# One piece of a causal filter as diagonal matmuls, and the gated expert biases as one fp16 pass

**Trace summary.** How to read it: one execution, slowest core, us unless ns; L and a number is a source line. 1 busy time by engine, 2 the same in 40 slices (tenths; PEclk the granted TensorE clock), 3 DMA queues, 4 the chain that set the end, 5 groups by cost and what they waited for, 6 DMA issues and landing times. The chain is left out here.

```text
span 2443.4 us, 49445 instructions
## 1 busy us (share of the span) xinstructions
PE 2167.6 (89%) x15501; PEld 1026.0 (42%) x15501; DVE 1805.8 (74%) x5650; ACT 1285.6 (53%) x2651; POOL 645.4 (26%) x700
## 2 busy tenths in 40 slices
PE   5466799859999984999999999999999985999998
PEld 4455557625555541233333333333333332555554
DVE  6899436567888865877777777777777736888875
ACT  6655245323333321777777777777777762333332
POOL 3433112113334332221111222221121101343433
PEclk8788899979999995999999999999999996999999
DMA  7000000020000001111111111111111101000000
GB/s 214 1 0 0 0 1 1 30 107 0 0 0 0 0 2 40 45 42 38 45 42 46 46 45 44 41 42 39 45 41 46 46 2 36 26 17 26 17 26 26
DMA packets 87015, 77.22 MB, mean 32 GB/s; under 512 B 32446, under 2 KB 77214, under 8 KB 86190
## 3 DMA queue, kind: packets, MB, share of 16 engines
q1 hardware_dynamic: 86838, 75.00, 10.3%
HBM read 49.21 MB, written 25.73 MB: 31 GB/s over the span
## 5 line engine op out<-in xcount | busy, mean ns | idle before, releaser
L1307 DVE CUSTOM_DVE_ANT_0 b_biased<-b_s_ps,b_bias_tab 128x512 bf16<-128x512 f32 x1024 | 666.0, 688 | 212.8 <-PE b_s_ps L1439 190.9
L1211 ACT ACTIVATE b_probsT<-b_t_ps,b_s_unscale 128x512 f32<-128x512 f32 x1024 | 646.1, 683 | 244.5 <-PE b_t_ps L1459 238.5
L1725 ACT ACTIVATE part_f<-experts__f,gscaled_f 128x256 f32<-128x256 f32 x512 | 214.6, 470 | 447.1 <-PE experts__f L1953 447.1
L1953 PE MATMUL experts__f<-w_hi_f,xT_hi_f 128*128 128x512 f16 x1024 | 391.1, 382 | 0.0
L1953 PE MATMUL experts__f<-w_lo_f,xT_hi_f 128*128 128x512 f16 x1024 | 391.1, 382 | 0.0
L1953 PE MATMUL experts__f<-w_hi_f,xT_lo_f 128*128 128x512 f16 x1024 | 390.9, 382 | 0.0
L1680 POOL TENSOR_TENSOR pair_f<-part_f 128x512 f32<-128x512 f32 x128 | 168.0, 1313 | 453.7 <-ACT part_f L1725 453.7
L1476 PE MATMUL b_o_ps<-b_probsT,b_v_sb 128*32 128x512 f32 x2048 | 272.8, 604 | 15.8 <-DVE b_o_tok L1338 13.7
L1150 POOL TENSOR_TENSOR b_parts<-b_xn,b_zero 128x512 f16<-128x512 f32 x64 | 67.1, 1049 | 819.1 <-ACT b_xn L1195 660.6
L1832 DVE SCALAR_TENSOR_TENSOR acc_f<-experts__f,gscaled_f,acc_f 128x256 f32<-128x256 f32 x384 | 185.8, 484 | 103.3 <-PE experts__f L1953 91.7
L1439 PE MATMUL b_s_ps<-b_k_stacks,b_q_stacks 48*128 48x512 f16 x1024 | 203.0, 393 | 32.6 <-DMA b_k_stacks<-b_probsT 22.0
(11 more groups left out here) (203 smaller groups left out, 3305.1 us busy)
## 6 DMA issues: line engine op xcount, KB each, us to landing
b_q_stacks<-b_q_parts SPq DMA_DIRECT2D x384, 32.0 KB, 1.8
b_k_stacks<-b_k_parts SPq DMA_DIRECT2D x384, 32.0 KB, 1.8
xres<-in_x_dram SPq DMA_DIRECT2D x16, 512.0 KB, 4.2
b_q_parts<-b_parts SPq DMA_DIRECT2D x32, 256.0 KB, 2.0
b_k_parts<-b_parts SPq DMA_DIRECT2D x32, 256.0 KB, 2.0
out_dram<-xres SPq DMA_DIRECT2D x16, 512.0 KB, 2.9
b_bias_tab<-b_ext SPq DMA_DIRECT2D x1, 4352.0 KB, 13.9
w_f<-in_few_dram SPq DMA_DIRECT2D x2, 2048.0 KB
```

The lines of the kernel that those rows point to most:

```text
L1211: act.activation(probsT[:, kt, 2 * hp + e, :], bank(t_ps, e, t)[:, :], ACT.Exp, scale=s_unscale[:, 0:1]).then_inc(exp_done, 1)
L1307: dve.tensor_tensor_reduce(out=biased[:, t % 2, e, :], in0=bank(s_ps, e, t)[:, :], in1=bias_tab[:, window * S:(window + 1) * S], scale=1.0 ...
L1725: act.activation(part[:, j % 2, e - 4, :], main[n][:, h * D:(h + 1) * D], ACT.Copy, scale=gscaled[:, par, j, e:e + 1]).then_inc(scalar_fre ...
L1953: ins = pe.matmul(main[n][:, :], xs[:, par, j, k, :], ws[:, k, n * 512:(n + 1) * 512], start=(m == 0), stop=(m == 3 * KD - 1))
```

**Timings so far.**

| what | value |
|---|---|
| profiled execution | 2445.14 us, span 2443.4 us |
| TensorE, VectorE, ScalarE, GpSimd busy over the span | 89%, 74%, 53%, 26% |
| filter stage, 210 to 240 us: TensorE, VectorE, ScalarE busy | 21.72, 29.48, 14.96 us of 30; granted clock 0.87 |
| first expert layer, 600 to 700 us: the same | 100.00, 80.08, 33.55 us of 100; granted clock 1.00 |
| second expert layer, 2200 to 2300 us: the same | 100.00, 81.32, 33.81 us of 100; granted clock 1.00 |
| VectorE waiting for the bias loads at the start of both expert layers | 13.7 us, 2 times |

**Computes.**

```python
x = x + spectral(layernorm(x))          # rfft in chunks of 64; low bins: attention, high bins: causal_conv
x = x + ffn(layernorm(x))
x = x + attention(layernorm(x))         # 16 heads, relative bias
x = x + ffn(layernorm(x))               # x: 16 x 512 x 256, float32

def causal_conv(x, dw, pw):             # for the real and the imaginary part of the high bins
    y = depthwise_conv(left_pad(x, 6), dw)      # 7 taps, one filter for each of 256 channels
    return pw @ gelu(y)                         # then gated, and transformed back

def ffn(x):                             # 8 experts, 256 -> 256, the top 2 of them kept
    logits = x @ gate_w.T + gate_b
    g = softmax(where(is_top2(logits), logits, -inf))
    return sum_e(g[e] * (x @ expert_w[e] + expert_b[e]))
```

**Patch.** In the filter stage the third piece (second half of the channels, real part) leaves ScalarE's first taps and VectorE's steps. TensorE makes it with seven fp32 matmuls that accumulate in PSUM, each with a diagonal matrix of one tap; VectorE builds the seven matrices at the start. TensorE makes the piece of batch i+1 ahead of the mixing of batch i, and Gelu reads it from PSUM.

In the expert layer gates and biases are split into a high and a low fp16 part. Each tile has 32 rows: high gates, low gates, high gates and zeros, against high biases twice, low biases and zeros. One fp16 matmul over these 32 rows takes the place of the fp32 matmul over 128 rows. The biases are loaded three times for each of the four tiles of a group (12 loads for 4), scaled and split at the start, and the last addition also undoes the scale.

```diff
 # filter stage
-        NV = NP_ - 1
+        NV = NP_ - 2
+        N_PE, N_POOL = NP_ - 2, NP_ - 1
+        ON_ACT = [n for n in range(NP_) if n != N_PE]
 # VectorE
+                k, r = PIECES[N_PE]
+                for t in range(TAPS):
+                    dve.tensor_scalar(diagonal[:, t, :], ident[:, :], taps[:, r, k, t:t + 1], None, ALU.mult
+                                      ).then_inc(diagonal_ready, 1)
 # ScalarE
-                        for n in range(NP_):
+                        for n in ON_ACT:
                             need(act, act_done, (i - 1) * NP_ + n + 1)
                             first_tap(i + 1, 1 - par, n)
...
+                            elif n == N_PE:
+                                act.wait_ge(convolved, i + 1)
...
-                            act.activation(act_f[:, k, lo:hi], filt[:, par, k, lo:hi], ACT.Gelu).then_inc(act_done, 1)
+                            src = conv_ps[par][:, 0:hi - lo] if n == N_PE else filt[:, par, k, lo:hi]
+                            act.activation(act_f[:, k, lo:hi], src, ACT.Gelu).then_inc(act_done, 1)
 # TensorE
+                def convolve(b, par):
+                    need(pe, act_done, b * NP_ + (N_PE + 1 - 2 * NP_))
+                    for t in range(TAPS):
+                        src, acc, tap = piece(b, par, N_PE, t)
+                        k, r = PIECES[N_PE]
+                        lo, hi = columns(r)
+                        ins = pe.matmul(conv_ps[par][:, 0:hi - lo], diagonal[:, t, :], src, start=(t == 0), stop=(t == TAPS - 1))
+                    ins.then_inc(convolved, 1)
+                pe.wait_ge(diagonal_ready, TAPS)
+                convolve(0, 0)
                 def slot(i, at, par):
+                    if at is None or at + 1 < B:
+                        convolve(i + 1, 1 - par)
                     if exists(at, 0):
                         pe.wait_ge(act_done, i * NP_ + NP_)

 # expert layer: loads
                 for j in range(TG):
-                    sp.dma_start(eb_rows[E * j:E * (j + 1), j, :], C.expert_b).then_inc(w_loaded, 16)
+                    for c in range(3):
+                        at = 32 * j + E * c
+                        sp.dma_start(eb_rows[at:at + E, :], C.expert_b).then_inc(w_loaded, 16)
 # VectorE, each group
+                    need(dve, gT_done, G)
+                    dve.tensor_scalar(gate_parts[:, :, 0:3:2, :], gates[:, :, :].unsqueeze(2).broadcast_to([P, TG, 2, E]), 1.0,
+                                      None, ALU.mult).then_inc(parts_ready, 1)
+                    dve.wait_ge(parts_ready, G * 2 + 1)
+                    dve.tensor_tensor(gate_parts[:, :, 1, :], gates[:, :, :], gate_parts[:, :, 0, :],
+                                      ALU.subtract).then_inc(parts_ready, 1)
 # VectorE, each tile
-                    dve.tensor_tensor(acc[:, j, :], acc[:, j, :], bias_ps[:, 0:D], ALU.add).then_inc(acc_step, 1)
+                    dve.scalar_tensor_tensor(acc[:, j, :], bias_ps[:, 0:D], unscale[:, 2:3], acc[:, j, :], ALU.mult,
+                                             ALU.add).then_inc(acc_step, 1)
 # VectorE, once in each layer
+                dve.tensor_reduce(wmax[:, 2:3], eb_rows[:, :], AX.X, ALU.max,
+                                  apply_absolute_value=True).then_inc(wmax_ready, 1)
+                dve.tensor_reduce(is_lo[:, :], ident[:, :].rearrange("p (j c e) -> p j c e", j=TG, c=4)[:, :, 2, :], AX.XY,
+                                  ALU.add).then_inc(eb_step, 1)
+                dve.wait_ge(eb_step, 1)
+                dve.tensor_scalar(is_hi[:, :], is_lo[:, :], -1.0, 1.0, ALU.mult, ALU.add).then_inc(eb_step, 1)
...
                 weights_lo(0)
+                dve.tensor_scalar(eb_hi[:, :], eb_rows[:, :], scale[:, 2:3], None, ALU.mult).then_inc(eb_step, 1)
+                dve.wait_ge(eb_step, 3)
+                dve.scalar_tensor_tensor(eb_lo[:, :], eb_rows[:, :], scale[:, 2:3], eb_hi[:, :], ALU.mult,
+                                         ALU.subtract).then_inc(eb_step, 1)
+                dve.wait_ge(eb_step, 4)
+                dve.tensor_scalar(eb_lo[:, :], eb_lo[:, :], is_lo[:, 0:1], None, ALU.mult).then_inc(eb_step, 1)
+                dve.wait_ge(eb_step, 5)
+                dve.scalar_tensor_tensor(eb_parts[:, :], eb_hi[:, :], is_hi[:, 0:1], eb_lo[:, :], ALU.mult,
+                                         ALU.add).then_inc(eb_step, 1)
                 gates_before_exp(0)
 # TensorE
-                    pe.transpose(gT_ps, gates[:, :], ident[:, :]).then_inc(gT_done, 1)
+                    pe.matmul(gT_ps, gate_parts[:, :, :, :].rearrange("p t c e -> p (t c e)"), eye[:, :], start=True,
+                              stop=True).then_inc(gT_done, 1)
...
-                            pe.matmul(bias_ps[:, 0:D], gT[:, :], eb_rows[:, j, :], start=True,
-                                      stop=True).then_inc(bias_done, 1)
+                            rows = slice(32 * j, 32 * (j + 1))
+                            pe.matmul(bias_ps[:, 0:D], gT[rows, :], eb_parts[rows, :], start=True, stop=True,
+                                      tile_position=(32 * j, 0)).then_inc(bias_done, 1)
```

More of the change, by code:

```diff
@@ L311, in mix_high @@
         out_ps = [ctx.enter_context(nc.psum_tensor(f"h_out_ps{n}", [P, 2, D], F32)) for n in range(2)]
+        conv_ps = [ctx.enter_context(nc.psum_tensor(f"h_conv_ps{n}", [P, 512], F32)) for n in range(2)]
         taps, pwT, idft, loaded = C.taps, C.mix_wT, C.idft_sb, C.mix_loaded
@@ L317, in mix_high @@
         h = sb("h", [P, TG, KD, P])
+        diagonal = sb("diagonal", [P, TAPS, P])
         zeroed = sem("zeroed")
@@ L329, in mix_high @@
         inverted = sem("inverted")
+        diagonal_ready = sem("diagonal_ready")
+        convolved = sem("convolved")
         added = sem("added")
@@ L333, in mix_high @@
         NP_ = len(PIECES)
-        NV = NP_ - 1
+        NV = NP_ - 2
+        N_PE, N_POOL = NP_ - 2, NP_ - 1
+        ON_ACT = [n for n in range(NP_) if n != N_PE]
+        NA = len(ON_ACT)
         STEPS = (TAPS - 1) * NV
@@ L369, in slot @@
                     if exists(at, 0):
-                        pool.wait_ge(tap0_done, i * NP_ + NP_)
+                        pool.wait_ge(tap0_done, i * NA + NA)
                         for t in range(1, TAPS):
-                            src, acc, tap = piece(i, par, NV, t)
+                            src, acc, tap = piece(i, par, N_POOL, t)
                             pool.wait_ge(product_ready, i * (TAPS - 1) + t)
@@ L389, in products @@
                     for t in range(1, TAPS):
-                        src, acc, tap = piece(b, par, NV, t)
+                        src, acc, tap = piece(b, par, N_POOL, t)
                         need(act, pool_step, b * (TAPS - 1) + (t + 1 - TAPS))
@@ L432, in filter_batch @@
                             if t == 1:
-                                dve.wait_ge(tap0_done, b * NP_ + n + 1)
+                                dve.wait_ge(tap0_done, b * NA + n + 1)
                             else:
@@ L1560, in token_ffn @@
         gw_hi = sb("gw_hi", [P, KD, E], F16)
+        eye = sb("eye", [P, P], F16)
         gw_lo = sb("gw_lo", [P, KD, E], F16)
         gate_b = sb("gate_b", [P, TG, E])
[L1563 to L1567, removed]
+        eb_rows = sb("eb_rows", [P, D])
+        eb_hi = sb("eb_hi", [P, D], F16)
+        eb_lo = sb("eb_lo", [P, D], F16)
+        eb_parts = sb("eb_parts", [P, D], F16)
+        is_lo = sb("is_lo", [P, 1])
+        is_hi = sb("is_hi", [P, 1])
+        wmax = sb("wmax", [P, 3])
+        wmax_all = sb("wmax_all", [P, 3])
+        scale = sb("scale", [P, 3])
+        unscale = sb("unscale", [P, 3])
         iota8 = sb("iota8", [P, TG, E])
@@ L1586, in token_ffn @@
         grec = sb("grec", [P, TG])
-        gates = sb("gates", [P, P])
+        gates = sb("gates", [P, TG, E])
+        gate_parts = sb("gate_parts", [P, TG, 4, E], F16)
         gscaled = sb("gscaled", [P, 2, TG, E])
-        gT = sb("gT", [P, P])
+        gT = sb("gT", [P, P], F16)
         acc = sb("acc", [P, TG, D])
@@ L1611, in token_ffn @@
         logits_done = sem("logits_done")
+        eb_step = sem("eb_step")
+        parts_ready = sem("parts_ready")
         gate_step = sem("gate_step")
@@ L1662, in _ @@
             def _(pool):
-                pool.memset(eb_rows[:, :, :], 0.0).then_inc(zeroed, 1)
-                pool.memset(gates[:, :], 0.0).then_inc(const_ready, 1)
+                pool.memset(eb_rows[:, :], 0.0).then_inc(zeroed, 1)
+                pool.memset(gate_parts[:, :, :, :], 0.0).then_inc(const_ready, 1)
+                pool.tensor_copy(eye[:, :], ident[:, :]).then_inc(const_ready, 1)
                 pool.memset(mhalf[:, :], -0.5).then_inc(const_ready, 1)
@@ L1683, in sum_parts @@
                     pool.tensor_tensor(rest[:, b, :], pair[:, b, 0, :], pair[:, b, 1, :], ALU.add).then_inc(rest_ready, 1)
-                pool.wait_ge(const_ready, 3)
+                pool.wait_ge(const_ready, 4)
                 rstd_of(0)
```

(23 more changed lines are left out.)

**After the run.** The changed kernel takes 2423.01 us (median of 4 runs, 2421.44 to 2423.74), the kernel before 2447.74 us in the same comparison: a ratio of 0.99, 95% interval 0.9888 to 0.9912. That is 24.7 us less, where 46 us were forecast.

What follows compares the result with a forecast made beforehand. The prediction took TensorE as the bound in the expert layers and VectorE, working without gaps, in the filter stage. Its terms, 41 - 7 + 12 = 46 us gained, gave 2402 us, with a range of 2384 to 2424.

Steps and rivals of the forecast that it cites:

- The bias matmul: Expert layers, TensorE: 256 fp16 columns in one pass remove about 0.32 us from each of 128 tiles, 41 us.
- VectorE off the path: Expert layers: VectorE, busy 80%, gets two small operations a group and a slightly longer last addition; should stay hidden.
- The starts of the two expert layers: Chain on VectorE behind the loads: more bias loads and small operations cost 3 to 4 us each, 7 in all.
- The filter stage: VectorE's 10.6 us batch falls to a ScalarE and TensorE loop of 9.7 us; 16 batches, less diagonals: 12 us gained.
- The way to be slower: Filter stage: clock stays low, convolution takes 5.3 us in series with the mix, about 2505 us; chance of slower 0.03.

**Why the forecast of 46 us was right in its direction and too large.**

The change gained 24.7 us (2447.74 to 2423.01). Two causes make that number. The filter stage by itself gained 18.2 us (2429.62 us with it alone), most of it because TensorE, with more to do, kept its full clock. The bias part gained only 6.6 us on top of it: about 15 us of TensorE's time, less about 8 us at the starts of the two expert layers. The new bias matmul has another array form than its neighbours (32 rows among 128), and the change of form and back costs 0.20 us a tile. That the time lies inside the range of 2384 to 2424 us, by 1 us, is luck in part: the filter stage gave 6 us more than forecast, for a reason that the prediction did not have.

- **The bias matmul, forecast 41 us: the step that failed.** The prediction took the new matmul at its 256 columns, 0.11 us in place of the 0.43 us of the fp32 form, so 0.32 us for each of 128 tiles; a change of array rows was given 3 us in all. Such a matmul does run 0.12 us: issued twice in a row, the second started 0.12 us behind the first and the kernel grew by 13.3 us. But the 32-row form stands alone between matmuls of 128 rows. Its weights were loaded only 0.01 us ahead of it, those of the expert matmul behind it likewise, where between two expert matmuls the next load begins about 0.2 us ahead of its matmul. So the bias costs 0.315 us a tile, and 0.115 us a tile was saved in place of 0.32. With the same fp16 matmul over all 128 rows, and nothing else changed, the loads were early again, the bias cost 0.115 us, and the kernel took 2396.79 us: 26.2 us less. That is the missing part (0.20 us for 128 tiles is 25.6 us); the 41 us hold for a matmul of its neighbours' form. That kernel adds up the biases of four tiles; one that keeps them apart, with zeros in the rows of the other tiles, wasn't tried. The Trainium skill, TensorEngine Tiling (Array Packing), "Key Properties", says of this: "Mode switching requires drain: Changing tiling mode (not just tile) drains the TensorE". By that rule TensorE drains twice a tile here, and the trace agrees: two late loads a tile, 0.20 us together.
- **VectorE off the path, right.** Its extra operations in the expert layers, for each group and tile, were expected to stay hidden. It rose from 80.08 to 88.03 us busy of 100 in the first expert layer, and TensorE stayed at 100.00. With the bias matmul over all 128 rows VectorE stood at 90.32 and TensorE still at 100.00.
- **The starts of the two expert layers, forecast 7 us: right.** From the weight load to the first expert matmul the two layers took 30.96 and 29.38 us, before 27.22 and 25.42: 7.7 us together, from twelve bias loads in place of four (1.3 us later in the first layer), the split of the biases (1.6 us) and smaller operations.
- **The filter stage, forecast 12 us, measured 18.2: near in size, but its reason did not hold.** The prediction took VectorE, working without gaps, for what set a batch of about 10.6 us, and counted 0.8 us a batch for coming down to a loop of ScalarE and TensorE of 9.7 us. That loop set the batches of before already: they took their mixing and 6.66 us, 10.00 us with a mixing of 3.34 us and 12.68 us with one of 6.02 us, and in the whole stage ScalarE waited 78.8 us for TensorE's turning, behind the mixing, and 2.5 us for VectorE's steps. The 10.6 us was a mean over batches at either clock. The change took only 0.42 us a batch from the loop (9.58 us in place of 10.00 us), about the one first tap of 0.38 us that ScalarE no longer makes. The clock gave most: the 14 mixings between the first and the last took 63.5 us before and 46.7 us after. Against that the first mixing starts 6.3 us later (4.7 us in the kernel with the filter stage alone), where the prediction took off 1 us for the diagonals.
- **What kept the clock was TensorE's added work.** With VectorE relieved and ScalarE spared as in the change, but one convolution matmul of seven left, the kernel took 2438.5 us, 15.5 us more than with all seven. TensorE then waited 2.64 us a batch, its granted clock was 0.77 to 0.90 in windows of 30 us, and the 14 mixings took 67.2 us, though a batch beside its mixing was as short as in the change (about 6.24 us). With all seven matmuls the granted clock is 1.00 in the same windows, and all mixings behind the first take 3.24 to 3.35 us. So the relief of VectorE without the work that replaces it left little: 2.7 us, if the bias part is worth 6.6 us of the 9.3 us by which that kernel was faster than the one before. A kernel that adds the work to TensorE and leaves VectorE as it was wasn't tried.
- **The way to be slower, a convolution at the low clock, did not come.** The convolutions behind the first two took 2.96 us. The prediction reckoned with the low clock as a danger only, and not with the added work raising it.

**What to carry to other kernels.**

When a small matmul is put among full ones, price it from the distance between its neighbours, and keep their array form if the array would have to change to another and back: here the form of 128 rows cost 0.115 us a tile, that of 32 rows 0.315 us. Where TensorE waits in each round of a loop (here 3.46 us) and its granted clock shows under 1.00, work moved into that wait can pay twice. So read the clock of the window before the load of the other engines, and see whether a round grows with TensorE's part of it: an engine that is always busy, as VectorE was here, need not be the one that sets the pace. And a gain from taking work off a busy engine should be tried without the work that replaces it, before it is put down to that engine.

**What was not expected of the hardware.**

TensorE did six matmuls a batch more and the kernel was 15.5 us faster for it (2438.5 to 2423.01 us): with one convolution matmul of seven the mixings took up to 6.39 us, at a granted clock of 0.51, and with all seven 3.34 us, at 1.00. And TensorE's busy time hid what the change of array form costs: windows of the changed kernel show it busy 100.00 us of 100, while ahead of the 128 bias matmuls its weight loads paused for 0.43 us each in the mean, with no releaser.
